# Attention normalisation in the first down projection: reciprocal denominators by way of DRAM instead of selector products

## The chip, the cores and the metric

The kernel runs on one core of one Trainium2 chip, as a single program in which five engines work side by side: TensorE (PE in the profile), VectorE (DVE), ScalarE (ACT), GpSimd (POOL) and SyncE (SP, which only issues transfers here). The metric is the device time of one execution in microseconds, lower is better; the median of the runs is compared.

## The reference

Two layers over an input x of 2 batches, 512 positions and 512 columns, all in float32. In each layer the normalised input goes to an attention branch and to a gated feed-forward branch, and both results are added to x.

```python
x = L0_attn_x
xn = _layernorm(x)
x = x + _L0_attn_ref(xn, w_qkv, w_o) + _L0_ffn_ref(xn, gate_..., up_..., down_...)
xn = _layernorm(x)
x = x + _L1_attn_ref(xn, bv_q, bv_k, bv_v) + _L1_ffn_ref(xn, w1, w3, w2, lora_...)
```

What the change touches is the end of the first attention: 32 heads of 16 columns (8 key and value heads), causal softmax, and the output product.

```python
probs = jax.nn.softmax(scores, axis=-1)
out = jnp.einsum('bhst,bhtd->bhsd', probs, values)
out = out.transpose(0, 2, 1, 3).reshape(bs, seq, N_HEADS * HEAD_DIM)
return out @ w_o
```

The softmax's division is left to the end: `out` comes out of the attention stage not yet divided, with each head's denominator as one further row beside its 16 value rows, and the division happens in the stage of this change.

## The kernel before, in words

The program is a row of stages; each gives every engine its own list of instructions, and the engines meet through semaphores. The stage here is `down0_stage` (L1237 to L1590): the down projection of the first feed-forward block, with the output product of the first attention added into the same PSUM banks.

*The down projection.* The hidden layer has 14 chunks of 128 columns (CH0 = 14). For each chunk o of the first batch: SP loads 256 KB of w_down into one of four slots (`sp_load`, L334, once DVE has used chunk o - 4); PE makes a low-rank factor, three chunks ahead (`pe_factor`, L340); DVE multiplies the two (`dve_combine`, L347), ACT takes the high part (`act_whi`, L356), DVE the low part (`dve_wlo`, L362). The hidden chunk itself is split the same way: ACT makes h_hi (`act_hhi`, L368), GpSimd h_lo (`pool_hlo`, L379). Then `pe_chunk` (L385) runs 12 matmuls of 128x512 (three passes for each of four tiles of positions) and one factor product. PE goes through the 14 chunks of batch 0, then four w_o chunks of batch 0, then batch 1 likewise with the weights kept.

*The attention's output.* SP brings the undivided attention back from DRAM as 128-row tiles, (batch, c) for c in 0 to 3: "units" 0 to 7, two loads of 64 rows each (`load_att`, L1275), one unit behind each weight load from chunk 6 on. The denominators come as 32 rows a batch (L1294), twice over because the reciprocal is used as a high and a low part, 128 rows in all. DVE takes the reciprocal in two halves, behind its combines of chunks 6 and 7 (L1434). ACT rounds it to a high part (L1376), DVE subtracts for a low part (L1439).

*The selector products.* To divide, each of the 128 rows of a unit needs the reciprocal of its own head. `head_rows` is a constant of ones and zeros (512 KB, loaded at L1296, converted at L1373); `broadcast(n)` (L1512) is one matmul of it with the stacked reciprocals, and leaves in bank 6 or 7 the reciprocal of each row's head. DVE multiplies the unit by that bank (`normalise`, L1421), behind its combines of chunks 11, 12, 13 and then between the low parts of w_o. PE runs broadcasts 0 to 5 behind chunks 7 to 12 and 6 and 7 inside the w_o chunks.

*w_o.* Four loads of 256 KB into the same four slots (`load_wo`, L1281), behind all of w_down. ACT converts them (`wo_half`, L1360): parts 0 and 1 ahead of its h_hi of chunk 13, parts 2 and 3 behind it, as its list is written (L1377). DVE takes low parts (L1446).

*Order of the loads.* Everything goes through SP's one queue in the order of `sync` (L1274 to L1316): w_down 4 and 5, denominators, head_rows, then w_down o and attention unit o - 6 for o = 6 to 13, w_o 0 to 3, binders, x (2 MB, for the residual sum, into the tile `res`, which is `e.acc`), factors and weights of layer 1.

Of the kernel before, what the change touches and what calls it, by code (L numbers as in the profile page):

```python
# [14 lines left out]
F32R = mybir.dt.float32r  # L15
ALU = mybir.AluOpType
ACT = mybir.ActivationFunctionType
AXX = mybir.AxisListType.X

P = 128  # L20
B, S, D = 2, 512, 512
T = B * S
NT = T // P
NJ = S // P
NC = D // P
HEADS, KV, HD = 32, 8, 16
REP = HEADS // KV
# [3 lines left out]
H1 = 4  # L31
# [25 lines left out]
def f32(ap):  # L57
    return ap.bitcast(F32)
# [1178 lines left out]
def down0_stage(nc, e, d, attention, small):  # L1237
    with ExitStack() as ctx:
        sb = lambda n, s, dt=F32: ctx.enter_context(nc.sbuf_tensor(n, s, dt))
        sem = lambda n: nc.alloc_semaphore(n)  # L1240
        down = e.down0 = Down0(nc, ctx, "down0", CH0, (ALU.mult, 1.0, ALU.mult), e.bank, d["w_down0"], e.lrd0, e.hid, False,
                               e.down0_raw, small, (2, 3, 0, 1, 4, 5, 6, 7))
        before = attention.before_down
        down.factor_free, down.hidden = before["factor_free"], before["hidden"]
        down.hi_home, down.lo_home = before["hi_home"], before["lo_home"]
        down.bank_free = {1: (down.eff, 2), **before["bank_free"]}
        res = e.acc

        att = e.xn[:, :, :].rearrange("p (b c) s -> p b c s", b=B)
# [2 lines left out]
        wo_lo = sb("wo_lo", [P, NC, D], F32R)  # L1252
        a_hi = sb("att_hi", [P, 2, S], F32R)
        a_lo = e.att_lo
        sel = sb("head_rows", [P, B * NC, P], F32R)
        sel_raw = sb("head_rows_raw", [P, B * NC, P])
        rden = sb("reciprocal_stack", [P, S], F32R)
        att_in, den_in, sel_in = [sem("att_in0"), sem("att_in1")], sem("den_in"), sem("sel_in")
        wo_hi_s, wo_lo_s, res_in = sem("wo_hi_ready"), sem("wo_lo_ready"), sem("res_in")
        sel_s, recip, rden_hi = sem("head_rows_ready"), sem("reciprocal"), sem("rden_hi")  # L1260
        rden_s, bc_mm, att_n = sem("rden_ready"), sem("broadcast_mm"), sem("att_normalised")
        a_hi_s, a_lo_s, o_mm = sem("att_hi_ready"), sem("att_lo_ready"), sem("att_out_mm")
        UNITS = [(b, c) for b in range(B) for c in range(NC)]

        bv = sb("bv", [3 * 32, P])
        sign, bind = sb("bind_sign", [3 * 32, P]), sb("bind", [3 * 32, P])
# [7 lines left out]
        def sync(sp):  # L1274
            def load_att(n):  # L1275
                b, c = UNITS[n]
                for k in range(2):
                    sp.dma_start(att[64 * k:64 * (k + 1), b, c, :],
                                 e.att_dram[b, 2 * c + k].rearrange("(h r) s -> h r s", h=REP)[:, 0:HD, :]).then_inc(att_in[b], 16)

            def load_wo(c):  # L1281
                o = CH0 + c
                sp.wait_ge(down.eff, o - 3)
                sp.dma_start(down.w_raw[:, o % 4, :], d["w_o"][c * P:(c + 1) * P, :]).then_inc(down.raw[o % 4], 16)

            for o in range(4, CH0):
                down.sp_load(sp, o)
                if o == 5:
                    sp.wait_ge(attention.up.mm, 4 * CH0)
                    for half in attention.att_stored:  # L1290
                        sp.wait_ge(half, 16 * (GROUPS // 2))
                    for b in range(B):
                        for copy in (slice(2 * b * HEADS, (2 * b + 1) * HEADS), slice((2 * b + 1) * HEADS, (2 * b + 2) * HEADS)):
                            sp.dma_start(den[copy, :],  # L1294
                                         e.att_dram[b].rearrange("g (h r) s -> (g h) r s", h=REP)[:, HD, :]).then_inc(den_in, 16)
                    sp.dma_start(sel_raw[:, :, :], d["head_rows"]).then_inc(sel_in, 16)  # L1296
                if 6 <= o < 6 + len(UNITS):
                    load_att(o - 6)
            for c in range(NC):
                load_wo(c)  # L1300
            sp.dma_start(bv[:, :], d["binders"]).then_inc(bv_in, 16)
            sp.dma_start(res[:, :, :], d["x"].rearrange("(t p) n -> p t n", p=P)).then_inc(res_in, 16)

            sp.dma_start(e.lr1_right[:, :], d["lr1"][:, D:LR1_FIRST]).then_inc(e.lr1_in, 16)
            sp.wait_ge(bc_mm, len(UNITS))
            sp.dma_start(e.den[0:96, 0:D], d["lr1"][:, 0:D]).then_inc(e.lr1_in, 16)
            sp.wait_ge(wo_lo_s, 2)
            sp.dma_start(e.up1_raw[0][:, 1], d["w_gate_up1"][1]).then_inc(e.up1_raw[1][1], 16)
            sp.wait_ge(wo_lo_s, NC)
            sp.dma_start(e.up1_raw[0][:, 0], d["w_gate_up1"][0]).then_inc(e.up1_raw[1][0], 16)  # L1310

            sp.wait_ge(bstep, BIND_STEPS)
            sp.dma_start(e.vrow_dram, bind[64:64 + H1, :]).then_inc(vrow_moved, 16)
            sp.wait_ge(vrow_moved, 16)
            sp.dma_start(e.vrow[:, :], e.vrow_dram.rearrange("h p -> (h p)").partition_broadcast(P)).then_inc(vrow_moved, 16)
            sp.wait_ge(*e.vrow_in)  # L1316
# [31 lines left out]
        def scalar(act):  # L1348
# [16 lines left out]
            for o in range(CH0):  # L1365
                ahead = o + down.AHEAD
                if o + 2 < CH0:
                    down.act_hhi(act, 0, o + 2)
                if ahead < CH0:
                    down.act_whi(act, ahead)  # L1370
                if o == 3:
                    act.wait_ge(sel_in, 16)
                    act.activation(sel[:, :, :], sel_raw[:, :, :], ACT.Copy).then_inc(sel_s, 1)  # L1373
                if o == 5:
                    act.wait_ge(recip, 2)
                    act.activation(rden[:, :], den[:, :], ACT.Copy).then_inc(rden_hi, 1)  # L1376
                if CH0 - 4 <= o < CH0 - 2:  # L1377
                    wo_half(2 * (o - CH0 + 4))
                    wo_half(2 * (o - CH0 + 4) + 1)
                if o == CH0 - 3:  # L1380
                    att_half(0)
                    att_half(1)
# [37 lines left out]
        def vector(dve):  # L1420
            def normalise(n):  # L1421
                b, c = UNITS[n]
                dve.wait_ge(bc_mm, n + 1)
                dve.wait_ge(att_in[b], 16 * 2 * NC)
                dve.tensor_tensor(att[:, b, c, :], att[:, b, c, :], e.bank[6 + n % 2][:, :],
                                  ALU.mult).then_inc(att_n, 1)

            for o in range(down.AHEAD, CH0):
                down.dve_combine(dve, o)
                if o in (6, 7):  # L1430
                    half = slice(S // 2 * (o - 6), S // 2 * (o - 5))
                    if o == 6:
                        dve.wait_ge(den_in, 64)
                    dve.reciprocal(den[:, half], den[:, half]).then_inc(recip, 1)  # L1434
                if o == 8:
                    dve.wait_ge(rden_hi, 1)
                    for b in range(B):
                        low = slice((2 * b + 1) * HEADS, (2 * b + 2) * HEADS)
                        dve.tensor_tensor(rden[low, :], den[low, :], f32(rden[low, :]), ALU.subtract).then_inc(rden_s, 1)  # L1439
                if o >= CH0 - 3:  # L1440
                    normalise(o - CH0 + 3)
                down.dve_wlo(dve, o)
# [32 lines left out]
                dve.wait_ge(down.full, t + 1)  # L1475
                dve.tensor_tensor(res[:, t, :], res[:, t, :], down.acc(t)[:, :], ALU.add).then_inc(e.sum0, 1)

            dve.wait_ge(res_in, 16)
            for t in range(NJ):
                total(t)  # L1480
                norm.dve_stats(dve, t)
# [27 lines left out]
            norm.dve_lo(dve, NJ + 2)  # L1509

        def tensor(pe):
            def broadcast(n):  # L1512
                b, c = UNITS[n]
                if n == 0:
                    pe.wait_ge(sel_s, 1)
                    pe.wait_ge(rden_s, B)
                if n >= 2:
                    pe.wait_ge(att_n, n - 1)
                pe.matmul(e.bank[6 + n % 2][:, :], sel[:, n, :], rden[:, :], start=True, stop=True).then_inc(bc_mm, 1)

            def wo_tile(b, c, i):

                n, own = NC * b + c, slice(i * P, (i + 1) * P)
# [2 lines left out]

            for o in range(CH0):
                down.pe_chunk(pe, 0, o)
                if 7 <= o < 7 + NC + 2:
                    broadcast(o - 7)  # L1530
            for c in range(NC):
                if c >= 1 and NC + c + 1 < len(UNITS):
                    broadcast(NC + c + 1)
                pe.wait_ge(a_lo_s, c + 1)
                pe.wait_ge(wo_lo_s, c + 1)
                for i in range(NJ):
                    last = wo_tile(0, c, i)
                    if c == NC - 1:
                        last.then_inc(down.full, 1)
                    if (c, i) == (NC - 1, 2):  # L1540
                        pe.wait_ge(att_n, len(UNITS))
                        pe.wait_ge(bstep, BIND_STEPS)
                        pe.transpose(e.bank[6][:, 0:64], bind[0:64, :], e.ident[0:64, 0:64]).then_inc(b_t, 1)
                if c < NC - 1:
                    last.then_inc(o_mm, 1)
# [481 lines left out]
def build(nc, d, out):  # L2027
# [3 lines left out]
    with ExitStack() as ctx:  # L2031
# [10 lines left out]
        e.q_hi, e.q_lo = dram("q_hi", (B, 2, FR, HEADS, S)), dram("q_lo", (B, 2, FR, HEADS, S))  # L2042
        e.k_hi, e.k_lo = dram("k_hi", (B, 2, FR, KV, S)), dram("k_lo", (B, 2, FR, KV, S))
        e.att_dram = dram("att", (B, KV, P, S))
        e.vrow_dram = dram("v_row", (H1, P))

        raw = sb("w_raw", [P, 4, D])
        chunked = raw[:, :, :].rearrange("p (a x) (y g m) -> p a (x y) g m", a=2, y=2, g=2)
# [159 lines left out]
```

## Time and profile before

| what | value |
|---|---|
| median of 3 runs | 654.97 us (654.96 to 655.46) |
| span of the profiled execution, first to last instruction | 653.4 us |
| what the median lies above that span | 1.6 us |
| PE busy | 647.6 us, 99% of the span |
| DVE, ACT, POOL busy | 414.1, 287.1, 243.3 us |
| DMA moved | 55.17 MB, mean 84 GB/s |

The profile is of one execution; the page gives its span and no other time of it. Times in the rows are microseconds from the span's start. The stage of the change lies at about 310 to 431 us. A matmul's shown duration (0.39 us) is longer than its step, since matmuls overlap; the distance of the starts counts. A DMA's "us to landing" runs from its issue to its semaphore. In the two DMA lines a digit is the mean busy share of the 16 DMA engines, in tenths.

### The profile page before, as it was taken

To read this page: it belongs to the slowest core of one execution; us is meant where nothing else is said; L and a number is where in the kernel's file an instruction comes from. 1 tells how busy PE (TensorE), PEld (TensorE's weight loads), DVE (VectorE), ACT (ScalarE), POOL (GpSimd) and SP (SyncE) were. 2 spreads that over 40 slices of the span, in tenths; PEclk is the share of its full clock that TensorE was granted. 3 is DMA by queue.
4 is the path that set the end of the run, shared out by engine and by line. 5 is a ranking of instruction groups with operands and counts; after the bars stand their busy time and mean duration, and the time that the engine had idled before them with its cause. 6 is when DMAs were issued, how large, how long until landed. Compare 5 with 4: busy or idle time off the path is not lost.

```text
span 653.4 us, 9996 instructions
## 1 busy us (share of the span) xinstructions
PE 647.6 (99%) x3480; PEld 495.7 (76%) x3480; DVE 414.1 (63%) x988; ACT 287.1 (44%) x558; POOL 243.3 (37%) x244
## 2 busy tenths in 40 slices
PE   8999999999999999999999999999999999999998
PEld 7887666666666666666888788888888888888886
DVE  6968777676777767771577564486655655646502
ACT  4333555455555555544345253264434444443321
POOL 4697333222333223321244548402234323323442
PEclk9999999999999999999999999999999999999999
DMA  9467344252232223030445501401011111012011
GB/s 308 144 180 156 97 124 124 59 144 82 80 78 50 80 80 79 18 114 18 122 160 181 179 17 37 128 1 34 32 34 47 51 33 34 32 33 80 10 56 65
DMA packets 24073, 55.17 MB, mean 84 GB/s; under 512 B 3892, under 2 KB 5144, under 8 KB 22968
## 3 DMA queue, kind: packets, MB, share of 16 engines
q1 hardware_dynamic: 23224, 54.21, 28.2%
q8 instruction: 28, 0.46, 0.3%
q10 hardware_dynamic: 800, 0.33, 0.2%
q14 instruction: 21, 0.17, 0.1%
HBM read 42.86 MB, written 11.54 MB: 83 GB/s over the span
## 4 chain that ended last, share of the span: by engine, by line
PE 95%; DMA 2%; DVE 1%; ACT 1%; POOL 0%; issue 0%; DVEq 0%; ACTq 0%
PE bank L52 26%; PE bank L53 25%; PE bank L54 25%; PE bank L1161 7%; PE bank L1192 6%; PE bank L1179 2%; PE bank L180 2%; DMA w_raw<-in_w_o 1%; PE bank L108 1%; PE bank L1168 1%; PE bank L344 1%; PE bank L1758 1%; DMA x<-in_x 0%; DVE down_w_lo L366 0%; DVE down_w_eff L353 0%; ACT down_w_hi L360 0%
## 5 line engine op out<-in xcount | busy, mean ns | idle before, releaser
L1105 DVE CUSTOM_DVE_ANT_0 bank<-bank,mask 128x512 f32<-128x512 f32 (+3 forms) x256 | 118.2, 523 | 42.5 <-PE bank L1161 42.3
L217 POOL TENSOR_TENSOR up_w_lo<-up_w_eff,up_w_hi 128x512 fp32r<-128x512 f32 x50 | 67.0, 1347 | 99.2 <-ACT up_w_hi L213 99.2
L382 POOL TENSOR_TENSOR down_h_lo<-hidden,down_h_hi 128x512 fp32r<-128x512 f32 x49 | 64.4, 1316 | 88.1 <-ACT down_h_hi L377 88.1
L52 PE MATMUL bank<-x0T_hi,up_w_hi 128*128 128x512 f32 x224 | 94.7, 423 | 0.0
L1057 ACT ACTIVATE probs<-bank 128x512 f32<-128x512 f32 x160 | 84.5, 597 | 22.3 <-PE bank L1179 22.3
L54 PE MATMUL bank<-x0T_lo,up_w_hi 128*128 128x512 f32 x224 | 88.5, 395 | 0.0
L53 PE MATMUL bank<-x0T_hi,up_w_lo 128*128 128x512 f32 x224 | 88.4, 395 | 0.0
L52 PE MATMUL bank<-down_w_hi,down_h_hi 128*128 128x512 f32 (+1 forms) x202 | 78.8, 390 | 0.4 <-POOL down_h_lo L382 0.4
L53 PE MATMUL bank<-down_w_hi,down_h_lo 128*128 128x512 f32 (+1 forms) x202 | 78.3, 388 | 0.0
L1008 POOL TENSOR_SCALAR_AFFINE_SELECT probs<-probs 128x512 f32<-128x512 f32 x64 | 40.0, 637 | 98.8 <-ACT probs L1057 98.8
L377 ACT ACTIVATE down_h_hi<-hidden 128x512 fp32r<-128x512 f32 x50 | 31.5, 631 | 89.7 <-PE bank L54 89.7
L284 DVE SCALAR_TENSOR_TENSOR up_gated<-up_tanh,bank 128x512 f32<-128x512 f32 x50 | 34.3, 686 | 43.4 <-ACT up_tanh L277 43.1
L1161 PE MATMUL bank<-k_stack,q_stack 48*128 48x512 f32 (+3 forms) x256 | 56.9, 342 | 0.0
L52 PEld LDWEIGHTS bank<-x0T_hi,up_w_hi 128*128 128x128 f32 x224 | 42.1, 188 | 17.2 <-issue 11.1
L1179 PE MATMUL bank<-q_stack,k_stack 49*128 49x512 f32 x160 | 54.0, 433 | 0.0
L290 DVE SCALAR_TENSOR_TENSOR hidden<-up_gated,bank 128x512 f32<-128x512 f32 x50 | 34.3, 685 | 29.5 <-PE bank L54 29.3
L1161 PEld LDWEIGHTS bank<-k_stack,q_stack 48*128 48x128 f32 x256 | 35.9, 185 | 22.1 <-issue 17.1
L213 ACT ACTIVATE up_w_hi<-up_w_eff 128x512 fp32r<-128x512 f32 x50 | 31.1, 630 | 49.0 <-DVE up_w_eff L204 49.0
L277 ACT ACTIVATE up_tanh<-bank 128x512 f32<-128x512 f32 x50 | 29.7, 595 | 46.5 <-PE bank L54 25.3
L54 PEld LDWEIGHTS bank<-x0T_lo,up_w_hi 128*128 128x128 f32 x224 | 42.1, 188 | 10.2
L53 PEld LDWEIGHTS bank<-x0T_hi,up_w_lo 128*128 128x128 f32 x224 | 42.3, 189 | 6.1
L1722 POOL TENSOR_SCALAR_AFFINE_SELECT weights_T<-weights_T 128x128 f32<-128x128 f32 x32 | 10.0, 311 | 93.4 <-ACT weights_T L1714 93.4
(176 smaller groups left out, 1391.9 us busy)
## 6 DMA issues: line engine op xcount, KB each, us to landing
w_raw<-in_w_gate_up SPq DMA_DIRECT2D x25, 512.0 KB, 3.5
w_raw<-in_w_down SPq DMA_DIRECT2D x25, 256.0 KB, 2.9
q_stack<-q_hi SPq DMA_DIRECT2D x32, 128.0 KB, 3.4
att<-att_T SPq DMA_DIRECT2D x16, 256.0 KB, 2.0
q_hi<-rope_hi SPq DMA_DIRECT2D x8, 256.0 KB
q_lo<-rope_lo SPq DMA_DIRECT2D x8, 256.0 KB
q_stack<-q_lo SPq DMA_DIRECT2D x16, 128.0 KB, 3.5
attention_or_xn<-att SPq DMA_DIRECT2D x16, 128.0 KB
```

The costliest lines, as they stand in the source:

```text
L52: pe.matmul(out, w_hi, m_hi, start=first, stop=False, skip_group_check=True)
L53: pe.matmul(out, w_lo, m_hi, start=False, stop=False, skip_group_check=True)
L54: return pe.matmul(out, w_hi, m_lo, start=False, stop=last, skip_group_check=True)
L217: pool.tensor_tensor(self.half(self.w_lo[:, o % 2], k), self.half(self.w_eff, k), f32(self.half(self.w_hi[:, o % 2], k)), ALU.subtract).th ...
L284: dve.scalar_tensor_tensor(out=self.ut[:, b, :], in0=self.th[:, b, :], scalar=1.0, in1=self.product_bank(o, b, 0)[:, :], op0=ALU.add, op1= ...
L382: pool.tensor_tensor(self.h_lo[:, k % 2, :], self.hid[:, o, b * S:(b + 1) * S], f32(self.h_hi[:, k % 2, :]), ALU.subtract).then_inc(self.h ...
L1008: pool.affine_select(out=diag, in_=diag, compare_op=ALU.is_ge, fill=0.0, base=0, pattern=[[0, REP], [1, P]], channel_multiplier=-1).then_i ...
L1057: act.activation(pt[:, BLOCK_OF[KEY_PIECES[p]], :, :], key_ring(g, p).bank(("keys", g, p))[:, :].rearrange("p (h s) -> p h s", h=REP), ACT ...
L1105: dve.tensor_tensor_reduce(out=own, in0=own, in1=e.mask[:, S - w:S], scale=1.0, scalar=NEG, op0=ALU.add, op1=ALU.max, accum_out=rmax[:, i ...
L1161: last = pe.matmul(bank[:, n * w:(n + 1) * w], qst[K, slot, h + n, i * P:(i + 1) * P], kst[K, slot, 0:w], start=(n == 0), stop=(n == nh - ...
L1179: pe.matmul(key_ring(g, p).bank(("keys", g, p))[:, :], kst[K, slot, j * P:(j + 1) * P], qst[K, slot, :, i * P:(i + 1) * P], start=True, st ...
L1192: last = pe.matmul(bank[32 * h:32 * (h + 1), j * P:], e.v[:, b, j, kv, :], pt[:, own, h, :], start=(j == 0), stop=(j == NJ - 1), skip_grou ...
```

## The change

The eight selector products, the selector constant and its conversion, the stacked high and low parts and their bookkeeping go. The denominators are loaded once, 64 rows; DVE takes reciprocals of these. SP, behind the w_down load of chunk 10, waits for the reciprocals, stores them to DRAM (128 KB), waits for that store, and reads batch 0's rows back, each head's row sixteen times, as four tiles of 128 rows (256 KB each); batch 1's four reads follow the w_down load of chunk 12. The rows lie in `e.acc`, which is still free then. `normalise` multiplies by these tiles in place of a PSUM bank. x, which goes to the same place, is loaded in two halves, each once its batch's four units are normalised. The layer 1 factor load that waited for the products follows these. PE's batch 1 tiles in banks 6 and 7 wait for the first normalise.

```diff
-        down.bank_free = {1: (down.eff, 2), **before["bank_free"]}
...
-        sel = sb("head_rows", [P, B * NC, P], F32R)
-        sel_raw = sb("head_rows_raw", [P, B * NC, P])
-        rden = sb("reciprocal_stack", [P, S], F32R)
+        rden_rows = e.acc
...
+        down.bank_free = {1: (down.eff, 2), 6: (att_n, 1), 7: (att_n, 1), **before["bank_free"]}
...
+            def load_rden(b):
+                for c in range(NC):
+                    own = e.rden_dram[b, c * P // HD:(c + 1) * P // HD, :]
+                    sp.dma_start(rden_rows[:, NC * b + c, :],
+                                 own.unsqueeze(1).to_broadcast([P // HD, HD, S])).then_inc(rden_in[b], 16)
...
                     for b in range(B):
-                        for copy in (slice(2 * b * HEADS, (2 * b + 1) * HEADS), slice((2 * b + 1) * HEADS, (2 * b + 2) * HEADS)):
-                            sp.dma_start(den[copy, :],
-                                         e.att_dram[b].rearrange("g (h r) s -> (g h) r s", h=REP)[:, HD, :]).then_inc(den_in, 16)
-                    sp.dma_start(sel_raw[:, :, :], d["head_rows"]).then_inc(sel_in, 16)
+                        sp.dma_start(den[b * HEADS:(b + 1) * HEADS, :],
+                                     e.att_dram[b].rearrange("g (h r) s -> (g h) r s", h=REP)[:, HD, :]).then_inc(den_in, 16)
+                if o == 10:
+                    sp.wait_ge(recip, 2)
+                    sp.dma_start(e.rden_dram.rearrange("b h s -> (b h) s"), den[0:B * HEADS, :]).then_inc(rden_out, 16)
+                    sp.wait_ge(rden_out, 16)
+                    load_rden(0)
+                if o == 12:
+                    load_rden(1)
                 if 6 <= o < 6 + len(UNITS):
                     load_att(o - 6)
...
-            sp.dma_start(res[:, :, :], d["x"].rearrange("(t p) n -> p t n", p=P)).then_inc(res_in, 16)
+            for b in range(B):
+                sp.wait_ge(att_n, NC * (b + 1))
+                sp.dma_start(res[:, NJ * b:NJ * (b + 1), :],
+                             d["x"][b * S:(b + 1) * S].rearrange("(t p) n -> p t n", p=P)).then_inc(res_in, 16)
...
-            sp.wait_ge(bc_mm, len(UNITS))
...
-                if o == 3:
-                    act.wait_ge(sel_in, 16)
-                    act.activation(sel[:, :, :], sel_raw[:, :, :], ACT.Copy).then_inc(sel_s, 1)
-                if o == 5:
-                    act.wait_ge(recip, 2)
-                    act.activation(rden[:, :], den[:, :], ACT.Copy).then_inc(rden_hi, 1)
...
             def normalise(n):
                 b, c = UNITS[n]
-                dve.wait_ge(bc_mm, n + 1)
+                dve.wait_ge(rden_in[b], 16 * NC)
                 dve.wait_ge(att_in[b], 16 * 2 * NC)
-                dve.tensor_tensor(att[:, b, c, :], att[:, b, c, :], e.bank[6 + n % 2][:, :],
+                dve.tensor_tensor(att[:, b, c, :], att[:, b, c, :], rden_rows[:, NC * b + c, :],
                                   ALU.mult).then_inc(att_n, 1)
...
-                        dve.wait_ge(den_in, 64)
-                    dve.reciprocal(den[:, half], den[:, half]).then_inc(recip, 1)
-                if o == 8:
-                    dve.wait_ge(rden_hi, 1)
-                    for b in range(B):
-                        low = slice((2 * b + 1) * HEADS, (2 * b + 2) * HEADS)
-                        dve.tensor_tensor(rden[low, :], den[low, :], f32(rden[low, :]), ALU.subtract).then_inc(rden_s, 1)
+                        dve.wait_ge(den_in, 16 * B)
+                    dve.reciprocal(den[0:B * HEADS, half], den[0:B * HEADS, half]).then_inc(recip, 1)
...
-            def broadcast(n):
-                b, c = UNITS[n]
-                if n == 0:
-                    pe.wait_ge(sel_s, 1)
-                    pe.wait_ge(rden_s, B)
-                if n >= 2:
-                    pe.wait_ge(att_n, n - 1)
-                pe.matmul(e.bank[6 + n % 2][:, :], sel[:, n, :], rden[:, :], start=True, stop=True).then_inc(bc_mm, 1)
...
-                if 7 <= o < 7 + NC + 2:
-                    broadcast(o - 7)
...
-                if c >= 1 and NC + c + 1 < len(UNITS):
-                    broadcast(NC + c + 1)
```

## Rows read from the trace of the kernel before

**Rows 1.** The page: busy time, granted clock in 40 slices, shares of the chain.

```profile
PE 647.6 (99%) x3480; PEld 495.7 (76%) x3480; DVE 414.1 (63%) x988; ACT 287.1 (44%) x558; POOL 243.3 (37%) x244
...
PEclk9999999999999999999999999999999999999999
...
PE 95%; DMA 2%; DVE 1%; ACT 1%; POOL 0%; issue 0%; DVEq 0%; ACTq 0%
```

**Rows 2.** Waits of PE over the span: total us, times, longest.

```profile
PE bank L732 <- POOL v_ones L538: 1.8, 1, 1.8
...
PE bank L52 <- POOL down_h_lo L382: 0.4, 1, 0.4
```

**Rows 3.** Tile head_rows: duration ns min/median/max, first and last start.

```profile
L1519 PE MATMUL bank<-reciprocal_stack,head_rows x8: 388/389/389, 344.0 to 368.8; 128*128 128x512 f32 x8
```

**Rows 4.** Timeline of PE: start us, us; two factor products.

```profile
339.42 0.40 PE L344 MATMUL bank<-lrd 96*128 96x512 f32 x1
...
342.39 0.40 PE L344 MATMUL bank<-lrd 96*128 96x512 f32 x1
```

**Rows 5.** Chain that ended last, in order of time, 347 to 361.

```profile
347.73 9.42 DMA w_raw<-in_w_o
...
357.71 0.62 ACT down_h_hi L377
...
358.40 1.81 POOL down_h_lo L382
...
360.26 0.50 PE bank L52
```

**Rows 6.** DMA in 341 to 344.5: busy tenths and GB/s, 40 slices.

```profile
DMA  3132222123222232222222223222323132365993
GB/s 117 70 140 94 94 94 70 70 94 117 94 94 94 94 117 94 94 94 94 94 94 94 94 94 117 94 94 94 117 94 117 70 117 94 117 187 117 234 211 140
```

**Rows 7.** DMA in 360 to 363: GB/s, 40 slices.

```profile
GB/s 273 300 300 300 246 273 246 355 355 273 437 382 382 355 410 437 382 355 410 410 410 437 410 410 437 382 410 410 410 355 437 437 410 355 437 355 382 410 410 437
```

**Rows 8.** Timeline of SP's issues: start us, us.

```profile
320.38 1.72 SPq L1294 DMA_DIRECT2D den_or_left_factors<-att  x4
...
322.16 0.41 SPq L1296 DMA_DIRECT2D head_rows_raw<-in_head_rows  x1
...
333.17 1.10 SPq L1278 DMA_DIRECT2D attention_or_xn<-att  x2
...
335.82 0.33 SPq L337 DMA_DIRECT2D w_raw<-in_w_down  x1
...
345.38 9.02 SPq L1284 DMA_DIRECT2D w_raw<-in_w_o  x4
```

**Rows 9.** DMA issues at 314.67, 324.28, 343.16, 345.38, 347.73; last: us to landing.

```profile
w_raw<-in_w_down SPq DMA_DIRECT2D x1, 256.0 KB, 2.3
...
w_raw<-in_w_down SPq DMA_DIRECT2D x1, 256.0 KB, 7.1
...
w_raw<-in_w_down SPq DMA_DIRECT2D x1, 256.0 KB, 9.9
...
w_raw<-in_w_o SPq DMA_DIRECT2D x1, 256.0 KB, 11.1
...
w_raw<-in_w_o SPq DMA_DIRECT2D x1, 256.0 KB, 9.4
```

**Rows 10.** Timeline of DVE: start us, us.

```profile
335.71 1.74 DVE L1434 RECIPROCAL den_or_left_factors<-den_or_left_factors 128x256 f32<-128x256 f32 x1
...
347.62 0.68 DVE L1425 TENSOR_TENSOR attention_or_xn<-attention_or_xn,bank 128x512 f32<-128x512 f32 x1
...
348.65 1.36 DVE L366 TENSOR_TENSOR down_w_lo<-down_w_eff,down_w_hi 128x512 fp32r<-128x512 f32 x1 [0.36 <-ACT down_w_hi L360]
```

**Rows 11.** The page: DMA issues of the attention store, last: us to landing.

```profile
att<-att_T SPq DMA_DIRECT2D x16, 256.0 KB, 2.0
```

**Rows 12.** DMA in 375 to 379 (v_rows, issued 375.05): GB/s, 40 slices.

```profile
GB/s 0 0 0 0 0 164 0 0 0 0 0 0 82 143 164 246 184 184 164 205 164 164 143 205 102 164 143 82 62 21 0 0 0 0 0 0 0 0 0 0
```

More of the change, by code:

```diff
@@ L1254, in down0_stage @@
         a_lo = e.att_lo
-        sel = sb("head_rows", [P, B * NC, P], F32R)
-        sel_raw = sb("head_rows_raw", [P, B * NC, P])
-        rden = sb("reciprocal_stack", [P, S], F32R)
-        att_in, den_in, sel_in = [sem("att_in0"), sem("att_in1")], sem("den_in"), sem("sel_in")
+        rden_rows = e.acc
+        att_in, den_in, rden_out = [sem("att_in0"), sem("att_in1")], sem("den_in"), sem("reciprocals_out")
+        rden_in = [sem("reciprocal_rows_in0"), sem("reciprocal_rows_in1")]
         wo_hi_s, wo_lo_s, res_in = sem("wo_hi_ready"), sem("wo_lo_ready"), sem("res_in")
-        sel_s, recip, rden_hi = sem("head_rows_ready"), sem("reciprocal"), sem("rden_hi")
-        rden_s, bc_mm, att_n = sem("rden_ready"), sem("broadcast_mm"), sem("att_normalised")
+        recip, att_n = sem("reciprocal"), sem("att_normalised")
         a_hi_s, a_lo_s, o_mm = sem("att_hi_ready"), sem("att_lo_ready"), sem("att_out_mm")
         UNITS = [(b, c) for b in range(B) for c in range(NC)]
+        down.bank_free = {1: (down.eff, 2), 6: (att_n, 1), 7: (att_n, 1), **before["bank_free"]}
         bv = sb("bv", [3 * 32, P])
@@ L1476, in total @@
                 dve.tensor_tensor(res[:, t, :], res[:, t, :], down.acc(t)[:, :], ALU.add).then_inc(e.sum0, 1)
-            dve.wait_ge(res_in, 16)
+            dve.wait_ge(res_in, 16 * B)
             for t in range(NJ):
@@ L1540, in tensor @@
                     if (c, i) == (NC - 1, 2):
-                        pe.wait_ge(att_n, len(UNITS))
                         pe.wait_ge(bstep, BIND_STEPS)
@@ L2044, in build @@
         e.att_dram = dram("att", (B, KV, P, S))
-        e.vrow_dram = dram("v_row", (H1, P))
+        e.vrow_dram, e.rden_dram = dram("v_row", (H1, P)), dram("reciprocals", (B, HEADS, S))
         raw = sb("w_raw", [P, 4, D])
@@ L2176 @@
     mask = np.where(after, np.float32(NEG), np.float32(0.0))
-    heads = np.zeros((B, 2, HEADS, B, NC, P), np.float32)
-    for c in range(NC):
-        for p in range(P):
-            for b in range(B):
-                heads[b, :, c * (P // HD) + p // HD, b, c, p] = 1.0
-    heads = heads.reshape(P, B * NC, P)
     cat = lambda *a: np.concatenate(a, axis=1)
@@ L2188 @@
         "w_o": np.ascontiguousarray(i["L0_attn_w_o"]),
-        "cos": cos, "sin": sin, "head_rows": heads,
+        "cos": cos, "sin": sin,
         "ident": np.eye(P, dtype=np.float32),
```

## The prediction, made before the changed kernel was run

> **What bounds the kernel now.** I read the page first. TensorE (PE) is busy for 99% of the span at a granted clock of 1.00 in every slice, and it holds 95% of the chain that ended last [rows 1]. So a matmul taken out of PE's order pays its full step, and anything that makes PE wait is paid in full too. The list of what PE waited for has one entry after the kernel's start, 0.4 us for the low part of a hidden chunk [rows 2]. The chain in order of time says where it comes from: the second load of the output weights (w_o) is under way for 9.42 us, ScalarE (ACT) converts it, only then makes h_hi of chunk 13, GpSimd makes h_lo, and PE starts chunk 13 at 360.26 [rows 5]. The stage of this change is thus already bounded, once, by a load that lands late. The eight products are matmuls; what replaces them is loads. The question is what the loads ahead of chunk 13 do.
>
> Why does a 256 KB load take so long? A w_down load issued at 314.67 lands in 2.3 us, one issued at 324.28 in 7.1, one at 343.16 in 9.9, and w_o's first in 11.1 [rows 9]. Between them SP issues two att loads beside each weight load, 1.10 us of issue the pair [rows 8]. Now the DMA line: for most of 341 to 344.5 the busy share stands at 0.2 to 0.3 and the rate at 94 GB/s [rows 6], while with all engines at work the rate is about 410 GB/s [rows 7]. A plateau of a quarter of 16 engines, at about a quarter of the full rate, is four engines. An att load reads four blocks of 16 rows (four heads), so I read it as one engine to a block. They are the same four each time: if they rotated, the weight loads, which use all 16, would not fall ever further behind. I call them the four. The Trainium skill, DMA: Bandwidth & Descriptors, section on why a DMA increments its semaphore by 16, has the rule for this: the engine count is the largest number up to 16 that divides the slowest dimension of both access patterns, and this kind of queue takes the lowest-numbered engines. The trace agrees for the att loads [rows 6].
>
> The price on the four: from the landing of the load issued at 324.28 (331.4) to that of the one issued at 343.16 (353.05) there are six steps [rows 9], so 3.61 us a step. In a step each of the four moves 64 KB of att and 16 KB of weight: 0.045 us per KB, 2.9 us for an att pair, 0.7 us for a weight load. A step of PE takes 2.97 us [rows 4], so the four fall behind by 0.6 us a step.
>
> **The change part by part.**
>
> *Eight products go.* Each is one 128x512 matmul [rows 3]. Between the two factor products of rows 4 lie 13 matmuls in 2.97 us, 0.228 us each. Eight give 1.8 us: six of them ahead of chunk 13, two (0.46 us) behind it.
>
> *Work of other engines goes.* The head_rows load (512 KB, 32 KB an engine), two of four denominator loads, two conversions on ACT and two subtractions on VectorE (DVE). PE waits for none of these [rows 2], so they save nothing by themselves; the loads do relieve the four.
>
> *The store and its round trip.* Reciprocals are done at 335.71 + 1.74 = 337.45 [rows 10]. SP, after the w_down load of chunk 10, waits for them, stores 128 KB and waits for the store: a 256 KB store lands in 2.0 us [rows 11]; I take 2.0, as its fixed part dominates. So SP stands still until 339.5. Before, it issued att pair 4 at 333.17 and the load of chunk 11 at 335.82. Queued behind the wait: att pairs 4 to 7, w_down of chunks 11 to 13, all four w_o loads, binders, x.
>
> *The reads.* Eight loads of 256 KB, each reading eight head rows sixteen times. The trace of before has no such load. By the att pattern (one engine to a block of the source) they use eight engines, 32 KB of each per load, 128 KB for a batch of four: 5.8 us on each of the eight. Do the eight include the four? I assume so, since every load of the rows, narrow or wide, meets the four [rows 9]. By the page just named they do, eight lowest engines over four lowest; the sum by it is the one below. Bounds for a batch: 0 if they miss the four; 2.9 us if spread over 16; above, the rate of the only broadcast in the trace (v_rows, 256 KB in 1.8 us [rows 12]), 7.2 us. I take 5.8, which lies nearest the last row.
>
> *The four, in order.* Two denominator loads less put the load of chunk 6 at about 321.2 [rows 8]; unqueued it lands by 324, and four steps of 3.6 bring chunk 10 to 338.4. Then the four are idle until the reads. An unqueued load needs 2.3 - 0.7 = 1.6 us besides its transfer [rows 9]:
> first batch 339.5 + 1.6 + 5.8 = 346.9; att pair 4 and chunk 11: 350.5; att pair 5 and chunk 12: 354.1; second batch, att pair 6 and chunk 13 (5.8 + 2.9 + 0.7): 363.5; att pair 7 and first w_o: 367.1; second w_o: 367.8.
> Before, the second w_o landed at 347.73 + 9.4 = 357.1 [rows 9], and chunk 13 began 3.15 us later [rows 5]. ACT still converts both ahead of h_hi of chunk 13, so chunk 13 begins at about 371.0, 10.7 us later. Chunks 11 and 12 also start late, by under 1.5 us; that and the six products saved ahead vanish inside this wait. Less the two products behind: **+10.2 us**. PE is then full again to the end, so nothing gives it back.
>
> *Normalise reads two SBUF tiles.* It took 0.68 us with a PSUM operand; a DVE operation on two SBUF tiles took 1.36 beside GpSimd [rows 10]. That is up to 0.7 us each, 5.4 us in all, on a DVE that is waiting for loads; if DVE had no such wait, three of these would lie ahead of w_lo of chunks 11 to 13.
>
> *x arrives in halves,* after the fourth and eighth normalise. 1 MB at 410 GB/s [rows 7] and 1.6 us is 4.2 us; the eighth normalise follows the last w_o part, so x is there near 380, ahead of the first residual sum (after PE's four w_o chunks, near 385). Without PE's delay it would come about when the sum wants it, and PE needs the sums only four chunks later.
>
> *PE's clock.* PE would stand idle for about 11 us (359.6 to 371). The longest idle here is 1.8 us, with the clock at 1.00 after it [rows 1, 2]; no row is near. Bounds: nothing, or chunk 13's 12 matmuls at half speed (1.2 GHz), 2.7 us more. I take the middle, 1.4. The Trainium skill, TensorE: Matmul & The Clock Gate, Part 1, says that the lower level is the default and activity lifts it. By that alone the sum would go to the upper bound. No row here shows it.
>
> **Sum:** 653.4 + 10.2 + 1.4 = 665.0 for the span. The three runs lie 1.6 us above the span (654.97), so 666.6.
>
> **Rivals.**
> 1. *Reads spread over 16 engines.* The v_rows broadcast keeps a rate that four engines could not give [rows 12]; against it, the att loads' four blocks. A batch costs 2.9, second w_o lands at 362.0, chunk 13 at 365.1: +4.9 - 0.46 = +4.4, 659.4.
> 2. *Repeated reads run at v_rows' pace.* 7.2 a batch: 2.8 us more, 668.0 to 670.7 by the clock.
> 3. *The reads miss the four.* Then only SP's round trip counts: att pair 4 is issued after the four reads (0.55 us each) at 341.7, chunk 11 lands at 346.9, second w_o at 358.4, PE +1.3 - 0.46 = +0.8: 655.8, no change to be told.
> 4. *The loads are hidden, and the products' step is all that is left: faster.* Place: the second w_o load. If it lands by 357.6 the kernel is not slower; if by about 356, chunk 13 doesn't wait and 1.8 + 0.4 us are saved, 652.8. For it: 40 KB less on each of the four early on, worth 1.8 us. Against: SP's standstill leaves the four idle for over 2 us, and case 3 misses the point even with the reads free.
>
> **How the numbers follow.** Forecast case 0.66 (own range 664 to 669); rival 1 0.12; rival 2 0.12; rival 3 0.06; rival 4 0.04. The range 659 to 671 leaves out rivals 3 and 4. A measurement of this kernel tells about 0.2%, 1.3 us, from no change: faster 0.04 (rival 4), the same 0.06 (rival 3), slower 0.90.
>
> **What would show it.** In the trace after: the reads with a busy share near 0.5 and some 180 GB/s; the w_down load of chunk 13 landing 15 us or more after issue; ACT waiting on w_o until about 367; PE idle near 10 us ahead of chunk 13, and the same order as before behind it. A share near 0.9 under the reads is rival 1; weight loads landing in 3 to 4 us while reads run is rival 3. The prediction is wrong if w_o's second load lands before 362, or if ACT's wait for it isn't what PE waits for.

## The result, and the profile after

| | before | after |
|---|---|---|
| median of 5 runs | 654.96 us (654.69 to 655.46) | 669.97 us (668.25 to 672.18) |
| span of the profiled execution | 653.4 us | 666.5 us (the run of 668.25) |

The ratio is 1.0225, 95% interval 1.0204 to 1.0246: slower by 2.25%. The forecast was 666.6 in a range of 659 to 671.

The page of the changed kernel, in the order of [rows 1]: PE has eight instructions less, its share falls from 99% to 97%, the clock has a slice at 0.7, and SP's issues appear in the chain with 3%.

```profile
PE 649.0 (97%) x3472; PEld 496.2 (74%) x3472; DVE 415.0 (62%) x986; ACT 285.1 (43%) x556; POOL 243.2 (36%) x244
...
PEclk9999999999999999999999799999999999999999
...
PE 92%; SPq 3%; DMA 2%; DVE 1%; ACT 1%; issue 0%; POOL 0%; DVEq 0%; ACTq 0%
```

What PE waited for, to hold against [rows 2] (total us, times, longest): the low part of a hidden chunk costs 10.9 in place of 0.4, and a factor product waits 1.4 for DVE.

```profile
PE bank L52 <- POOL down_h_lo L382: 10.9, 3, 9.8
...
PE bank L344 <- DVE down_w_eff L353: 1.4, 1, 1.4
```

SP's timeline, to hold against [rows 8] (start us, us of issue): the load of chunk 10 is issued as before, then SP waits for the reciprocals until 337.63 and for the store until 339.92. The load of chunk 11, issued at 335.82 before, goes out at 343.57. From 345.76 on the issues themselves take long, 4.97 us for four reads where the first four took 2.42, so that the load of chunk 13 goes out at 353.50.

```profile
332.96 0.33 SPq L337 DMA_DIRECT2D w_raw<-in_w_down  x1
337.63 0.51 SPq L1301 DMA_DIRECT2D reciprocals<-den_or_left_factors  x1
339.92 2.42 SPq L1282 DMA_DIRECT2D acc<-reciprocals  x4
...
343.57 0.52 SPq L337 DMA_DIRECT2D w_raw<-in_w_down  x1
...
345.76 4.97 SPq L1282 DMA_DIRECT2D acc<-reciprocals  x4
...
353.50 1.29 SPq L337 DMA_DIRECT2D w_raw<-in_w_down  x1
```

The stretches of the reads (columns: busy us of PE, PEld, DVE, ACT, POOL, the granted clock, the DMA busy share and GB/s). Read in the way of [rows 6], where a quarter of the share was four engines, 0.52 to 0.53 at 194 to 198 GB/s is eight engines of 16; no view says which eight. In the last row PE has been idle since about 362 and its clock is down to 0.50, which is 1.2 GHz.

```profile
342.00:344.00 2.00, 2.00 (x11) 1.63 (x10) 1.36 (x1) 0.61 (x2) 1.28 (x1) 1.00 0.53 194
344.00:346.00 2.00, 2.00 (x10) 1.64 (x9) 1.01 (x2) 1.15 (x2) 0.86 (x1) 1.00 0.52 198
368.00:370.00 2.00, 0.00 (x0) 0.00 (x0) 0.66 (x2) 1.21 (x3) 0.00 (x0) 0.50 0.68 160
```

The loads of chunks 11 (issued 343.57) and 13 (issued 353.50), last column us to landing, to hold against [rows 9]: they land at 352.2 and 365.4.

```profile
w_raw<-in_w_down SPq DMA_DIRECT2D x1, 256.0 KB, 8.6
```
```profile
w_raw<-in_w_down SPq DMA_DIRECT2D x1, 256.0 KB, 11.9
```

DVE's timeline, to hold against [rows 10]: the combines of chunks 11 and 13 wait 5.31 and 7.52 us for these loads. The first normalise takes 0.68, as from PSUM before; a later one, beside GpSimd, 1.77.

```profile
352.29 0.69 DVE L353 SCALAR_TENSOR_TENSOR down_w_eff<-bank,w_raw 128x512 f32<-128x512 f32 x1 [5.31 <-DMA w_raw<-in_w_down]
352.89 0.68 DVE L1430 TENSOR_TENSOR attention_or_xn<-attention_or_xn,acc 128x512 f32<-128x512 f32 x1
...
365.43 0.69 DVE L353 SCALAR_TENSOR_TENSOR down_w_eff<-bank,w_raw 128x512 f32<-128x512 f32 x1 [7.52 <-DMA w_raw<-in_w_down]
...
375.73 1.77 DVE L1430 TENSOR_TENSOR attention_or_xn<-attention_or_xn,acc 128x512 f32<-128x512 f32 x1
```

And the end of the chain, to hold against [rows 5]: the second w_o load, ACT's conversion, h_hi and h_lo of chunk 13, PE at 371.93. The matmuls that follow step by 0.43 us, until 375.94, and by 0.23 to 0.24 from then on.

```profile
357.46 11.30 DMA w_raw<-in_w_o
368.79 0.61 ACT wo_hi L1374
...
369.92 0.62 ACT down_h_hi L377
370.61 1.28 POOL down_h_lo L382
371.93 0.80 PE bank L52
372.72 0.43 PE bank L53
...
376.39 0.24 PE bank L53
```

Chunk 13 starts 371.93 - 360.26 = 11.7 us later. Two products fewer behind it give 0.46 back, nine matmuls at 0.43 in place of 0.228 cost 1.8: 13.0 of the 13.1 us between the spans.

### The profile page after: what moved, and what is told of

It is laid out like the page before. It is cut to its first block, busy times and chain, and to the rows that moved or that the text cites. A ratio compares the mean times of both kernels' runs of the same rounds, so it can differ in the third digit from the quotient of the medians.

```text
span 666.5 us, 9981 instructions
## 1 busy us (share of the span) xinstructions
PE 649.0 (97%) x3472; PEld 496.2 (74%) x3472; DVE 415.0 (62%) x986; ACT 285.1 (43%) x556; POOL 243.2 (36%) x244
## 4 chain that ended last, share of the span: by engine, by line
PE 92%; SPq 3%; DMA 2%; DVE 1%; ACT 1%; issue 0%; POOL 0%; DVEq 0%; ACTq 0%
PE bank L52 25%; PE bank L54 24%; PE bank L53 24%; PE bank L1161 7%; PE bank L1192 6%; PE bank L1179 2%; PE bank L180 2%; DMA w_raw<-in_w_o 2%; PE bank L108 1%; SPq L1276 1%; SPq L1282 1%; PE bank L1168 1%; PE bank L344 1%; PE bank L1744 1%; DVE den_or_left_factors L1439 0%; DMA x<-in_x 0%
## 5 line engine op out<-in xcount | busy, mean ns | idle before, releaser
L52 PE MATMUL bank<-down_w_hi,down_h_hi 128*128 128x512 f32 (+1 forms) x202 | 79.9, 395 | 10.9 <-POOL down_h_lo L382 10.9
L52 PEld LDWEIGHTS bank<-down_w_hi,down_h_hi 128*128 128x128 f32 x202 | 38.5, 191 | 20.1 <-POOL down_h_lo L382 12.2
```

Of the source, the lines that this page charges most:

```text
L52: pe.matmul(out, w_hi, m_hi, start=first, stop=False, skip_group_check=True)
```

## The experiments

The theory was the prediction's: the reads and the stop of SP (its standstill until the store has landed) pile up in front of the last weight loads on those DMA engines that also carry the att loads. The first four runs take the change apart. The kernel before had 655.15 us beside them.

**No reads.** The store and SP's waits stay:

```diff
...
-                    load_rden(0)
-                if o == 12:
-                    load_rden(1)
...
-                dve.wait_ge(rden_in[b], 16 * NC)
+                dve.wait_ge(rden_out, 16)
...
-                dve.tensor_tensor(att[:, b, c, :], att[:, b, c, :], rden_rows[:, NC * b + c, :],
+                dve.tensor_tensor(att[:, b, c, :], att[:, b, c, :], att[:, b, c, :],
```

> The changed kernel with the store of the reciprocals and SP's wait for it kept, and the eight reads left out; normalise multiplies each unit by itself instead, so the output is not the reference's. Theory (the reads' share of the queue on the four engines of the att loads is the cost): SP goes on at about 339.9, the second w_o load lands near 356.6 as in the kernel before, chunk 13 starts near 360; 653.5 to 655.5 us. Rival 1 (SP's standstill and the late order of the loads is the cost): over 662 us. Rival 2 (normalise on two SBUF tiles is the cost): no change, 668 to 672 us, since normalise still reads two SBUF tiles.

Measured: 656.75 us (655.02 to 658.01), ratio 1.0022 (1.0012 to 1.0032). The reads are 13 of the 15 us, and both rivals are far off. It is 1.2 us more than the theory's upper figure. The second w_o load (under way in the first line of the chain) lands at 358.2, not 356.6, PE waits 2.2 us, and the clock falls after even that wait:

```profile
346.52 11.65 DMA w_raw<-in_w_o
...
361.33 0.50 PE bank L52
```
```profile
PE bank L52 <- POOL down_h_lo L382: 2.2, 1, 2.2
```
```profile
362.00:364.00 2.00, 2.00 (x7) 1.52 (x6) 2.00 (x2) 0.53 (x2) 2.00 (x2) 0.50 0.12 45
```

**Reads without the stop.** The same eight reads at the same places, of the undivided denominators' rows, which need no wait:

```diff
-                    own = e.rden_dram[b, c * P // HD:(c + 1) * P // HD, :]
+                    own = e.att_dram[b].rearrange("g (h r) s -> (g h) r s", h=REP)[c * P // HD:(c + 1) * P // HD, HD, :]
...
                 if o == 10:
-                    sp.wait_ge(recip, 2)
-                    sp.dma_start(e.rden_dram.rearrange("b h s -> (b h) s"), den[0:B * HEADS, :]).then_inc(rden_out, 16)
-                    sp.wait_ge(rden_out, 16)
                     load_rden(0)
```

> The changed kernel without the store and without SP's two waits; the eight reads stay where they are in SP's order and bring the denominators themselves (there since the attention stage), so each unit is multiplied by its denominator, not divided. Theory: the four engines never run empty, but still carry the reads; second w_o load near 365.5, 3.3 us earlier than in the changed kernel; 664 to 667 us. Rival 1 (standstill): 653 to 656 us. Rival 2 (the DRAM store followed by reads of the same rows is slow): 653 to 658 us.

Measured: 665.82 us (665.15 to 666.23), as the theory had it. The second w_o load's way in the chain ends at 365.7, where the theory had 365.5:

```profile
353.95 11.72 DMA w_raw<-in_w_o
```

**Neither reads nor stop.** No store, no waits, no reads, and each unit multiplied by itself as in the run without reads.

> The changed kernel with neither store, waits nor reads; normalise multiplies each unit by itself, so the output is not the reference's. What is left of the change: the eight products, the selector load, the conversions gone. Theory: 1.8 us for the products and the 0.4 us wait ahead of chunk 13, 652.4 to 653.4 us. Rival (the products were hidden behind something else): 654.5 to 655.5 us. Rival 2 (normalise on two SBUF tiles or x in two late halves costs): over 655.5 us.

Measured: 653.78 us, ratio 0.9979 (0.9970 to 0.9988): faster, by 1.4 us, where 1.8 to 2.7 was expected, so the gain was put too high. The list of PE's waits has none between 320 and 440 us. The four cases nearly add up: without the stop the reads cost 12.0 us (665.82 - 653.78), with it 13.2; the stop costs 3.0 without the reads (656.75 - 653.78) and 4.2 with them.

**Reads spread over 16 engines.** Each reciprocal row stored twice, so that the source of a read has 16 blocks:

```diff
-                    own = e.rden_dram[b, c * P // HD:(c + 1) * P // HD, :]
+                    own = e.rden_dram[b, c * P // HD:(c + 1) * P // HD].rearrange("h k s -> (h k) s")
                     sp.dma_start(rden_rows[:, NC * b + c, :],
-                                 own.unsqueeze(1).to_broadcast([P // HD, HD, S])).then_inc(rden_in[b], 16)
+                                 own.unsqueeze(1).to_broadcast([2 * P // HD, HD // 2, S])).then_inc(rden_in[b], 16)
...
-                    sp.dma_start(e.rden_dram.rearrange("b h s -> (b h) s"), den[0:B * HEADS, :]).then_inc(rden_out, 16)
-                    sp.wait_ge(rden_out, 16)
+                    for copy in range(2):
+                        sp.dma_start(e.rden_dram[:, :, copy, :].rearrange("b h s -> (b h) s"), den[0:B * HEADS, :]).then_inc(rden_out, 16)
+                    sp.wait_ge(rden_out, 32)
...
-        e.vrow_dram, e.rden_dram = dram("v_row", (H1, P)), dram("reciprocals", (B, HEADS, S))
+        e.vrow_dram, e.rden_dram = dram("v_row", (H1, P)), dram("reciprocals", (B, HEADS, 2, S))
```

> The changed kernel with the reciprocals stored twice, each row beside its copy, so that each read has sixteen row blocks in its source in place of eight; same bytes read, one store more. 
Measured: 668.24 us (667.43 to 668.70). The theory missed, and rival 3 has the time. But not its share: the engines are all busy, as the theory said, and in the second batch they move little more than eight did, 222 to 241 GB/s (last column), 13 to 15 a busy engine in place of 23. The first batch reaches 263, between 344 and 346. So spreading the reads costs the engine nearly as much as it gives: the second w_o load lands at 368.4, where the theory had 363.5. A part of the miss is the edit's own, since two stores hold SP for 2.9 us in place of 2.3.

```profile
350.00:352.00 2.00, 2.00 (x11) 1.63 (x10) 0.00 (x0) 0.00 (x0) 0.55 (x1) 1.00 1.09 222
352.00:354.00 2.00, 0.79 (x4) 0.33 (x2) 0.55 (x1) 0.00 (x0) 0.00 (x0) 1.00 1.03 241
```
```profile
356.48 11.90 DMA w_raw<-in_w_o
```

**Reads without repetition.** As many bytes, each row once, in the changed kernel's places:

```diff
-                    own = e.rden_dram[b, c * P // HD:(c + 1) * P // HD, :]
-                    sp.dma_start(rden_rows[:, NC * b + c, :],
-                                 own.unsqueeze(1).to_broadcast([P // HD, HD, S])).then_inc(rden_in[b], 16)
+                    n = NC * b + c
+                    sp.dma_start(rden_rows[:, n, :], d["x"][n * P:(n + 1) * P, :]).then_inc(rden_in[b], 16)
```

> The changed kernel with its store and waits, but each of the eight reads fetches 128 different rows of x (256 KB, 16 engines) in place of eight rows sixteen times; units are multiplied by x, so the output is not the reference's. Theory A (reading a row again and again is slow by itself, which is why spreading over 16 engines gave nearly nothing): the busy share stays near 1.0 but the rate rises to 370 GB/s and over, a batch takes about 2.9 us, the second w_o load lands near 363.5: 660 to 664 us. Theory B (any 1 MB put in front of the late loads costs this much, repeated or not): 666 to 670 us.

Measured: 664.46 us (663.45 to 664.85; the kernel before beside it 654.81), between the two and 0.5 us above A's upper figure. It is 5.5 us less than the changed kernel, about what half the price of both batches (5.8) would give. In the first batch the rate reaches 317 GB/s; in the second, with late att and weight loads under way too, the share is at 1.0 and the rate at 266. Repetition is a part of why spreading failed: 3.8 us lie between the two runs, of which the second store is some 0.6. What holds the rate down in the second batch stays open.

```profile
342.00:344.00 2.00, 2.00 (x10) 1.64 (x9) 1.29 (x1) 0.68 (x2) 1.29 (x1) 1.00 0.94 317
...
350.00:352.00 2.00, 2.00 (x10) 1.46 (x9) 1.16 (x2) 0.43 (x1) 0.00 (x0) 1.00 1.03 266
```

**Wider att loads.** One load a unit, eight blocks in its source in place of four:

```diff
-                for k in range(2):
-                    sp.dma_start(att[64 * k:64 * (k + 1), b, c, :],
-                                 e.att_dram[b, 2 * c + k].rearrange("(h r) s -> h r s", h=REP)[:, 0:HD, :]).then_inc(att_in[b], 16)
+                sp.dma_start(att[:, b, c, :],
+                             e.att_dram[b, 2 * c:2 * c + 2].rearrange("k (h r) s -> (k h) r s", h=REP)[:, 0:HD, :]).then_inc(att_in[b], 16)
...
-                dve.wait_ge(att_in[b], 16 * 2 * NC)
+                dve.wait_ge(att_in[b], 16 * NC)
```

> The changed kernel with one att load a unit, whose source has eight blocks, in place of two with four. Theory (one engine to a block; an att unit takes 1.45 us of eight engines in place of 2.9 of four): four units less 1.45 us each behind the stop, 5.8 us earlier for the second w_o load, chunk 13 near 366; 661 to 665 us. Rival (the number of blocks does not set the engines, or the reads alone set the end): 668 to 672 us.

Measured: 664.21 us (663.88 to 666.19), within the range: 5.8 us less than the changed kernel's 669.97 (the kernel before had 654.81 beside the one and 654.96 beside the other). The step behind it was smaller than the theory's. The second w_o load is issued at 352.96 and lands 11.91 later, at 364.9, which is 3.9 us earlier than in the changed kernel and not 5.8, and the spans of the two profiled runs differ by 3.9 too (662.6 and 666.5). That the medians differ by just the expected 5.8 is luck in part: the changed kernel's profile is of the fastest of its five runs.

```profile
352.96 11.91 DMA w_raw<-in_w_o
```

The same edit in the kernel before:

> The kernel before with one att load a unit, whose source has eight blocks. Theory: weight loads land in 3 to 5 us in place of 7 to 11, the w_o loads are no longer late and PE's 0.4 us wait ahead of chunk 13 goes; 654.3 to 654.8 us. Rival (the late loads come from the bytes, not from the engine count): landing times stay at 7 to 11 us, 655.0 to 655.3 us.

Measured: 654.92 us, ratio 1.0001 (0.9993 to 1.0010), above the expected range. The mechanism is there: the median of six w_down loads to landing (last column) is 4.0 us, first line, against 9.6 in the kernel before, second line, and PE's wait ahead of chunk 13 is gone. The gain in time is not there: 0.4 us is too little for these runs to tell.

```profile
w_raw<-in_w_down SPq DMA_DIRECT2D x6, 256.0 KB, 4.0
```
```profile
w_raw<-in_w_down SPq DMA_DIRECT2D x6, 256.0 KB, 9.6
```

**One batch later.** The changed kernel with the second batch behind the last w_o load:

```diff
-                if o == 12:
-                    load_rden(1)
...
             for c in range(NC):
                 load_wo(c)
+            load_rden(1)
...
                 dve.tensor_tensor(wo_lo[:, c, :], down.w_raw[:, (CH0 + c) % 4, :], f32(wo_hi[:, c, :]),
                                   ALU.subtract).then_inc(wo_lo_s, 1)
+            for c in range(NC):
                 normalise(NC + c)
```

> The changed kernel with the second batch of four reads moved from behind the w_down load of chunk 12 to behind the last w_o load, and DVE's four normalises of that batch moved behind the four low parts of w_o. Theory (each batch of reads holds the loads behind it for its own 5.4 us): second w_o load near 363.4 in place of 368.8, chunk 13 near 366.5; 661 to 665 us. Rival (only the first batch and the stop matter, as the second lies behind them): 667 to 671 us.

Measured: 661.38 us (660.41 to 662.30; before 655.12), as expected. The second w_o load lands at 362.6, where the theory had 363.4 and the changed kernel 368.8. PE's waits for h_lo come to 4.7 us with 3.4 the longest, and in the profiled run the clock stays at 1.00 behind it, where it fell after 2.2 us in the run without reads:

```profile
351.51 11.07 DMA w_raw<-in_w_o
```
```profile
PE bank L52 <- POOL down_h_lo L382: 4.7, 3, 3.4
```
```profile
362.00:366.00 4.00, 0.61 (x3) 0.22 (x2) 2.58 (x4) 3.39 (x7) 1.27 (x1) 1.00 0.67 226
366.00:370.00 4.00, 4.00 (x18) 3.27 (x18) 1.98 (x2) 1.71 (x4) 3.89 (x3) 1.00 1.04 246
```

**Everything earlier.** Wider att loads, reciprocals behind the combines of chunks 3 and 4, store behind the w_down load of chunk 8, wait and first reads behind that of chunk 9, second reads behind that of chunk 11 (the diff leaves out the att loads, shown above):

```diff
...
-                if o == 10:
+                if o == 8:
                     sp.wait_ge(recip, 2)
                     sp.dma_start(e.rden_dram.rearrange("b h s -> (b h) s"), den[0:B * HEADS, :]).then_inc(rden_out, 16)
+                if o == 9:
                     sp.wait_ge(rden_out, 16)
                     load_rden(0)
-                if o == 12:
+                if o == 11:
                     load_rden(1)
...
-                if o in (6, 7):
-                    half = slice(S // 2 * (o - 6), S // 2 * (o - 5))
-                    if o == 6:
+                if o in (3, 4):
+                    half = slice(S // 2 * (o - 3), S // 2 * (o - 2))
+                    if o == 3:
```

> The changed kernel with one att load a unit, reciprocals behind the combines of chunks 3 and 4 in place of 6 and 7, the store behind the w_down load of chunk 8 and the wait and first reads behind that of chunk 9, the second reads behind that of chunk 11. Theory (the cost is a queue that fills up too late, not the way by DRAM as such): SP stands still for under 1 us, second w_o load by 356, no wait of PE ahead of chunk 13; 652.3 to 653.8 us, faster than both kernels. Rival (reads of 2 MB cannot be carried beside the weights at any place): over 656 us.

Measured: 657.18 us (656.19 to 658.55), ratio 1.0036 (1.0024 to 1.0047). The theory missed, and the rival has the time. Chunk 12's combine waits 3.68 us for its load, behind the second batch, the second w_o load lands at 358.0 in place of by 356, and PE waits twice, 2.2 us together. The profile is of the fastest of six runs; what the others lost beyond that no view shows.

```profile
353.95 0.69 DVE L353 SCALAR_TENSOR_TENSOR down_w_eff<-bank,w_raw 128x512 f32<-128x512 f32 x1 [3.68 <-DMA w_raw<-in_w_down]
```
```profile
PE bank L52 <- POOL down_h_lo L382: 2.2, 2, 1.1
```

**Earlier, and the second batch behind w_o.** The two last edits together:

> The run called earlier (one att load a unit, reciprocals behind chunks 3 and 4, stop at chunk 9), with the second batch of reads behind the last w_o load and its normalises behind the low parts of w_o. Theory: second w_o load by 353, no wait of PE ahead of chunk 13, all eight products saved: 652.8 to 653.9 us, faster than both kernels by over 0.15%. Rival (DVE and GpSimd on SBUF tiles side by side, or x arriving late, take the gain): 654.5 to 657 us.

Measured: 653.42 us (653.04 to 654.14), ratio 0.9975 (0.9966 to 0.9984): faster than both kernels, and than the kernel before with the same wider att loads (654.92, with 654.81 beside it). The four w_o loads take 2.9 to 8.0 us to land, and the kernel's start is PE's longest wait:

```profile
DMA to landing us min/median/max: 2.9/4.6/8.0
```
```profile
PE bank L732 <- POOL v_ones L538: 1.8, 1, 1.8
```

The same with the att loads of both kernels:

> The same as late_second, but with the two att loads a unit of both kernels. Theory (the four engines carry 64 KB a unit): second w_o load near 356.8, a wait of PE ahead of chunk 13 of 0.5 to 1 us: 653.5 to 655.2 us, 0.5 us or more above late_second. Rival (the att loads' engines do not matter once the reads are out of the way): equal to late_second.

Measured: 660.67 us (659.59 to 661.20): 7.2 us for the shape of the att loads alone. The theory's direction held, its size was far off: 5.5 us above its range. A sum made afterwards, over all that the four have to carry, comes nearer. Eight units at 64 KB, one batch of 128 KB and nine weight loads of 16 KB are 784 KB, at 0.045 us a KB 35.4 us from 323 on, which with 1.6 gives 360 for the second w_o load. It lands at 361.1, and PE waits 4.3 us:

```profile
349.75 11.38 DMA w_raw<-in_w_o
```
```profile
PE bank L52 <- POOL down_h_lo L382: 4.3, 2, 3.6
```

## Why the prediction was right, and where it missed

*The bound.* PE's order, broken by late loads ahead of chunk 13: so it came out, through the same chain as in [rows 5].

*Engines of the reads.* Eight, and the four among them: the share and rate of the reads give the count, though not which engines by number. That the eight include the four was assumed, and follows from two runs. Had the reads missed the four, the second w_o load would have landed near 358.4 (rival 3); it landed at 368.8, and at 358.2 without the reads. And one att load over eight engines in place of two over four brought it to 364.9. So reads and att loads add up in front of the same load. The price of a read by engines alone is not the whole: over 16 engines it did not halve. The rule of the Trainium skill's page DMA: Bandwidth & Descriptors, section on why a DMA increments its semaphore by 16, agrees in the count: eight rows in the source, a share of 0.52 to 0.53.

*The order on the four.* Predicted and measured: SP goes on at 339.5 and 339.92; chunk 11 lands at 350.5 and 352.2; chunk 13 at 363.5 and 365.4; second w_o load at 367.8 and 368.8; PE starts chunk 13 at 371.0 and 371.93. The stop and the price of a batch, 5.8 us, were right to within a us or two; the second batch alone, moved away, was worth 6.2 us of that load's landing (368.8 - 362.6), and 8.6 between the medians (669.97 - 661.38), with the clock in it. One sign missed: the load of chunk 13 was to land 15 us or more after its issue and took 11.9, since SP, slowed in its issues, sent it out only at 353.50.

*Clock.* The middle of two bounds, 1.4, was taken with no row near it; that it came close is luck. Nine matmuls at half speed cost 1.8. The Trainium skill, TensorE: Matmul & The Clock Gate, Part 1, has the clock go back to its lower level after idling; the trace agrees, 0.50 (1.2 GHz) at the end of the wait of 9.8 us.

*The products.* Priced at 1.8, with 0.4 for the wait. Alone they gave 1.4 (no reads, no stop), and 1.7 in the best version. This step was a little too high; the wait of 0.4 in particular, taken away alone, gave nothing that can be told.

*Normalise and x.* The size of a normalise missed: up to 1.77 beside GpSimd, not 1.36. Nothing waited for it ahead of chunk 13. The second half of x was to be there near 380 and was issued only at 379.8, behind the eighth normalise, to land 5.4 us later; the first residual sum began at 387.9, so nothing waited for it either.

*Rival 1* had a wrong price, not only a small chance. It took a batch over 16 engines to cost half. The run with 16 engines took 668.24, not 659.4.

*Rivals 2 and 3.* The measured 669.97 lies above the forecast case's own range (664 to 669) and within that of rival 2 (668.0 to 670.7), but rival 2's reason is not what happened: it wanted 7.2 us a batch, and 1 MB at the 194 to 198 GB/s of the reads is 5.3 to 5.4. Rival 3 wanted weight loads landing in 3 to 4 us while reads run; those of chunks 11 and 13 took 8.6 and 11.9.

*Around the span.* Of the 3.4 us between the forecast and the median, 1.0 is the later start of chunk 13 and 0.4 the clock; nearly all the rest lies outside the profiled span. 1.6 was added; the profiled run has 1.75, but it is the fastest of five, and the median lies 1.7 higher. The spans of the runs go from 666.5 to 670.4 with the mean clock from 0.992 to 0.990. What the longer ones lost was not seen in a trace, and stays open. The medians of the kernel before lie within 0.4 us over all comparisons, while the ten runs of the changed kernel without reads, which waits for loads too, go from 655.02 to 658.01: five with a mean clock of 1.000 up to 656.30, five with 0.997 from 657.20 on. There the clock goes with the spread.

## What to carry to other kernels

When matmuls are replaced by transfers, don't weigh the bytes against the mean DMA rate: find which loads already land late, which engines their queue runs on (plateaus of the busy share in quarters or halves), and add the new loads there in the order of issue. A wait put into a queue that feeds everything costs more when much stands behind it: 3.0 us without the reads here, 4.2 with them. The way by DRAM itself was not at fault: issued where the queue has room, with wider att loads and with the batch that isn't needed yet behind the loads that are, it beat the products by 1.7 us; with the narrow att loads it lost by 5.5.

## What the runs showed of the hardware that was not expected

- Reads of eight rows sixteen times moved 194 to 198 GB/s on eight engines; reads of the same rows (stored twice) on 16 engines 222 to 241 GB/s in the second batch, at a busy share of 1.0, and 263 in the first. Reads of as many different rows reached 317 in the first batch, and 266 in the second.
- The issue of a load on SP's queue is not of fixed length. Four reads over eight engines took 2.42 us in the first batch and 4.97 us in the second, behind the first batch and two chunks' loads. Over 16 engines they took 2.49 and 2.46 in the same places. What holds the issue up was not tested.
- PE's clock fell to 0.50 behind a wait of 2.2 us in the run without reads and stayed at 1.00 behind one of 3.4 in the run with one batch later. The length of the wait alone does not decide it.
- VectorE multiplying two SBUF tiles of 128x512 took 0.68 us with GpSimd idle and up to 1.77 beside GpSimd.
